# Cross-attention and a ternary feed-forward layer on one core: the same work in another order across five engines

## The chip, the core and the metric

The kernel runs on one core of a Trainium2 chip. A core has TensorE (PE in the rows, with its weight loads as PEld), VectorE (DVE), ScalarE (ACT), GpSimd (POOL) and SyncE (SP), which here issues most transfers. Each works through its own list of instructions in order; semaphores tie the lists together. The metric is the device time of one run in microseconds (us).

## The reference

```python
def xattn(q, latent_kv, Wq, Wkv_expand, Wout):        # 16 heads of 16, 64 keys
    k, v = split(latent_kv @ Wkv_expand.T)
    scores = einsum('bhqd,bhkd->bhqk', heads(q @ Wq.T), heads(k)) / sqrt(16)
    attn = softmax(where(causal, scores, finfo.min))
    return (attn @ heads(v)) @ Wout.T

def linear_bit(x, w, g):
    xn = g * x * rsqrt(mean(x * x) + 1e-8)
    scale = 127 / clip(max(abs(xn)), 1e-4)
    xq = clip(round(xn * scale), -128, 127) / scale
    s = mean(abs(w))
    return xq @ (round(tanh(w / (s + 1e-8))) * arctanh(s)).T

x = x + xattn(layernorm(x), ctx, Wq, Wkv, Wout)
x = x + linear_bit(silu(linear_bit(n, w1, g1)) * linear_bit(n, w2, g2), w3, g3)   # n = layernorm(x)
```

x is 8 batches of 256 tokens of 256 values; the context has 64 rows of 64 per batch; the hidden layer has 1024 columns. All inputs are float32.

## The kernel before, in words

The program has a prologue, seven **attention iterations** (j = 0 to 6) and sixteen **hidden tiles** (T = 0 to 15, two of 128 tokens per batch). The order of each engine's instructions is written out by hand in one function per engine.

Iteration j works on four batches at once. PE computes the scores of batch j+1 (L604), transposes the exponentials of batch j (L561), subtracts the row maxima of j+1 (L620), computes queries of j+2 (L585), applies the values of j (L652) and the output projection (L661). ScalarE copies the transposed exponentials out of PSUM (L825), widens and copies the reciprocals (L831, L837), takes the exponentials of j+1 (`probs`, L845), quantises tokens of batch j-2 (`q_x`, L868), copies queries (L820), and in j = 2 to 4 takes the tanh of a weight matrix. In j = 5 it loads the table for a logarithm and back (L909, L912). GpSimd builds the block-diagonal keys (L348) and values (L360), scales, the halved sums of the exponentials (L379), the variance factors (L385 to L390), the token scales (L394, L398, L403), and spreads the steps of an arctanh of three numbers over j = 3 to 6 (L437 to L464). It also issues the three transfers that turn the int16 weights into bf16 (L470). VectorE finishes the row sums (L1021), adds the residual (L1035), takes the maxima (L1002 to L1011), measures and centres the batch before (L1040 to L1060) and divides (L1029).

A batch's token scale goes through: `token_max` (DVE) to `token_scales` (POOL) to `token_recip` (DVE) to `token_quant_scales` (POOL) to `quantise` (ACT) to a transposing transfer on SP's queue (`tokens_T`). Before, the second half of this lies in the next iteration.

Hidden tile T: PE multiplies by w1 and w2 (`up`, L747), ScalarE takes silu (L923), DVE multiplies (`gated`, hh, L1155), GpSimd multiplies by g3 (`gained`, L522), ScalarE squares and sums (L929), GpSimd makes the bound (`scales`, L527 to L534), DVE takes the maximum of the tile before (L1167) and its scales (L1173 to L1178), ScalarE quantises (L941), SP transposes (`hidden_T`), PE multiplies by w3 (`down`, L780), DVE adds the residual (`finish`, L1185), SP stores. Batches 6 and 7 get their token scales among these tiles, and batch 7 finishes its attention there. The last two tiles are transposed on PE. `keep_warm` and `fill` are multiplications whose results nobody reads.

## Time and profile before

| | us |
|---|---|
| median of 2 runs | 174.98 |
| those runs | 173.26 and 176.7 |
| the profiled execution | 172.03 |
| span of its trace | 170.0 |
| busy in the span: PE, DVE, ACT, POOL | 142.6, 139.6, 132.6, 121.1 |

The shares (84%, 82%, 78%, 71%) are means over stages. "Busy" counts an instruction's own duration. In brackets behind a row of the timeline stands how long the engine had sat idle before it and what it waited for.

### The profile page before, as it was taken

The numbers are of one execution on the slowest core, as the hardware profiler recorded it, in microseconds if no ns is written. First come the engines' busy times: TensorE is split into PE (matmuls) and PEld (weight loads), VectorE is DVE, ScalarE is ACT, GpSimd is POOL, SyncE is SP. The second block draws the span as 40 slices with busy tenths as digits, with TensorE's granted clock in tenths as the row PEclk, the third lists the DMA queues.
The fourth block names the chain that finished last, engine by engine and source line by source line (L and its number), as shares of the span: only waits on it lengthen the run. The fifth ranks groups of instructions, "written<-read, shape, count | busy, mean of one in ns | idle before, by whom it ended". The sixth has DMA issues, their size and how long they took to land.

```text
span 170.0 us, 3059 instructions
## 1 busy us (share of the span) xinstructions
PE 142.6 (84%) x972; PEld 96.7 (57%) x972; DVE 139.6 (82%) x276; ACT 132.6 (78%) x195; POOL 121.1 (71%) x214
## 2 busy tenths in 40 slices
PE   7998989889899898995995979877799729798472
PEld 7875856747577476673672746445465315353451
DVE  0545887999979979769797788999988878999982
ACT  3024998585696996967999997989989996999770
POOL 8440926729266695888737879999999998999720
PEclk9999999999999999999999999999999999999998
DMA  5999995000003320330330030252745574445612
GB/s 155 289 356 397 370 369 196 0 6 2 0 2 66 123 51 11 127 62 7 117 64 4 0 62 8 53 110 43 152 107 120 112 169 94 94 93 129 149 47 81
DMA packets 31983, 18.67 MB, mean 110 GB/s; under 512 B 23840, under 2 KB 30304, under 8 KB 31968
## 3 DMA queue, kind: packets, MB, share of 16 engines
q1 hardware_dynamic: 30992, 16.39, 36.1%
q0 software_dynamic: 432, 1.57, 2.6%
q10 hardware_dynamic: 544, 0.52, 1.1%
q8 instruction: 8, 0.13, 0.3%
q14 instruction: 7, 0.06, 0.1%
HBM read 9.04 MB, written 2.10 MB: 66 GB/s over the span
## 4 chain that ended last, share of the span: by engine, by line
DVE 30%; PE 25%; POOL 23%; issue 10%; ACT 7%; DMA 3%; SPq 1%; POOLq 0%; DVEq 0%; ACTq 0%
POOL w_in L522 7%; DVE max_part L1002 7%; PE bank L585 7%; POOL half_sum L379 6%; DVE c_max L1167 5%; DVE hh L1155 5%; PE bank L661 3%; PE wide L604 3%; DMA hT<-q_h 3%; DVE row_sum L1021 3%; PE wide L565 2%; PE bank L652 2%; DVE y L1185 2%; POOL r_h L529 2%; DVE fb_bn L1040 2%
## 5 line engine op out<-in xcount | busy, mean ns | idle before, releaser
L522 POOL TENSOR_TENSOR w_in<-hh,g3b 128x1024 f32<-128x1024 f32 x15 | 35.4, 2362 | 0.5 <-DVE hh L1155 0.5
L747 PE MATMUL wide<-wT,xqT 128*128 128x512 bf16 x128 | 30.9, 379 | 2.7 <-DVE hh L1155 2.5
L379 POOL TENSOR_TENSOR half_sum<-probs 128x512 f32<-128x512 f32 x16 | 20.0, 1271 | 17.7 <-ACT probs L845 17.4
L825 ACT COPY probsT<-bank 128x512 f32<-128x512 f32 x32 | 17.3, 597 | 8.3 <-PE bank L561 8.2
L780 PE MATMUL bank<-wT,hT 128*128 128x256 bf16 x112 | 14.6, 273 | 8.7 <-DMA hT<-q_h 8.7
L747 PEld LDWEIGHTS wide<-wT,xqT 128*128 128x128 f16 x128 | 11.8, 98 | 16.0 <-DVE hh L1155 3.7
L1167 DVE TENSOR_REDUCE c_max<-w_in 128x1 f32<-128x1024 f32 x16 | 19.4, 1213 | 1.0 <-POOL w_in L522 0.9
L923 ACT ACTIVATE w_in<-wide,dq_x 128x1024 f32<-128x1024 f32 x16 | 17.6, 1099 | 2.8 <-PE wide L747 2.8
L1155 DVE TENSOR_TENSOR hh<-w_in,wide 128x1024 f32<-128x1024 f32 x16 | 19.3, 1209 | 0.5 <-PE wide L747 0.4
L1002 DVE TENSOR_REDUCE max_part<-wide 128x16 f32<-128x1024 f32 x16 | 18.7, 1212 | 0.9 <-PE wide L604 0.8
L929 ACT ACTIVATE sq_junk<-hh,root_x 128x1024 bf16<-128x1024 f32 x16 | 18.2, 1139 | 1.4 <-DVE hh L1155 1.4
L780 PEld LDWEIGHTS bank<-wT,hT 128*128 128x128 f16 x112 | 10.2, 98 | 15.0 <-DMA hT<-q_h 13.1
L845 ACT ACTIVATE probs<-wide,ln_rstd 128x1024 f32<-128x1024 f32 x16 | 17.0, 1114 | 1.2 <-PE wide L620 1.2
L585 PE MATMUL bank<-xT,wqT 128*128 128x256 f32 x64 | 17.6, 402 | 0.0
L941 ACT ACTIVATE q_h<-w_in,qs_h 128x1024 f16<-128x1024 f32 x14 | 16.0, 1144 | 1.3 <-DVE qs_h L1176 1.3
L661 PE MATMUL bank<-woutT,attnT 128*128 128x256 f32 x64 | 15.6, 386 | 0.8 <-DVE attnT L1029 0.8
L561 PE MATMUL bank<-ident,probs 128*128 128x128 f32 x128 | 15.8, 277 | 0.0
L604 PE MATMUL wide<-k_diag,qT 64*128 64x256 f32 x128 | 15.8, 378 | 0.0
L561 PEld LDWEIGHTS bank<-ident,probs 128*128 128x128 f32 x128 | 13.8, 141 | 2.8 <-issue 2.3
L1021 DVE TENSOR_REDUCE row_sum<-half_sum 128x32 f32<-128x1024 f32 x8 | 9.7, 1216 | 5.8 <-POOL half_sum L379 5.7
L585 PEld LDWEIGHTS bank<-xT,wqT 128*128 128x128 f32 x64 | 11.0, 189 | 5.4 <-issue 4.5
L661 PEld LDWEIGHTS bank<-woutT,attnT 128*128 128x128 f32 x64 | 11.5, 190 | 3.7 <-DVE attnT L1029 2.2
(142 smaller groups left out, 294.3 us busy)
## 6 DMA issues: line engine op xcount, KB each, us to landing
out<-y SPq DMA_DIRECT2D x16, 128.0 KB, 2.0
wT<-w_int POOLq DMA_DIRECT2D x3, 512.0 KB, 3.0
w_in<-in_w1T SPq DMA_DIRECT2D x1, 1024.0 KB, 7.9
xT<-in_xT SPq DMA_DIRECT2D x1, 1024.0 KB, 12.1
x_sb<-in_x SPq DMA_DIRECT2D x1, 1024.0 KB, 13.6
w_in<-in_w2T SPq DMA_DIRECT2D x1, 1024.0 KB, 15.8
w_in<-in_w3T SPq DMA_DIRECT2D x1, 1024.0 KB, 15.2
x_sb<-in_x SPq DMA_DIRECT2D x2, 256.0 KB, 5.4
```

The source lines that it names most:

```text
L379: last = g.tensor_tensor(out=half_sum[:, t, :, :], in0=e[:, :, 0, :], in1=e[:, :, 1, :], op=ALU.add)
L522: g.tensor_tensor(out=c_h[:, t, :], in0=hh[:, t, :], in1=g3b[:], op=ALU.mult).then_inc(c_ready, 1)
L561: return nc.tensor.matmul(out, in_, ident[0:n, 0:n], is_transpose=True, start=True, stop=True)
L585: last = nc.tensor.matmul(bank5[:, oc * S:(oc + 1) * S], wqT[:, kc, oc * P:(oc + 1) * P], xT[:, kc, b * S:(b + 1) * S], start=(kc == 0), s ...
L604: last = nc.tensor.matmul(wide[:, n:n + PR * SK], qT[rows, c, t * P:(t + 1) * P], k_diag[rows, b % 2, c, :, :], start=(t == 1 and c == 0), ...
L661: last = nc.tensor.matmul(bank4[:, t * D:(t + 1) * D], attnT[:, c, t * P:(t + 1) * P], woutT[:, c, :], start=(c == 0), stop=(c == DC - 1))
L747: last = nc.tensor.matmul(wide[:, (w * 2 + n) * 512:(w * 2 + n + 1) * 512], xqT[:, T, w * DC + c, :], wT[:, cols:cols + 512], start=(c == ...
L780: last = nc.tensor.matmul(down_bank(T), h, w_cols[:, n, :], start=(n == 0), stop=(n == HC - 1))
L929: a.activation(sq_junk[:, t, :], hh[:, t, :], ACT.Square, scale=root_x[:, b, t, 1:2], accum_out=sum_sq[:, t:t + 1]).then_inc(sq_ready, 1)
L1002: v.tensor_reduce(out=max_part[:, 2 * t:2 * t + 2, 0, :], in_=by_head(wide, t).rearrange("p (g n) k -> p g n k", g=2), op=ALU.max, axis=AX ...
L1155: v.tensor_tensor(hh[:, t, :], gate[:, t, :], wide[:, H:2 * H], ALU.mult).then_inc(hh_ready, 1)
L1167: v.tensor_reduce(out=c_max[:, t:t + 1], in_=c_h[:, t, :], op=ALU.max, axis=AX.X, apply_absolute_value=True).then_inc(cm_ready, 1)
```

## The change

- **Token scales** of batch j-1 stay within iteration j: POOL's `factor` moves ahead of the halved sums, `token_scales` stands between the two halves, and DVE makes both the reciprocal and the quantising scale (`token_quant_scales`); POOL loses `fb_127a` and `qs_x`. ScalarE quantises at the end of iteration j instead of in the middle of j+1.
- **Weight steps**: the arctanh series, its range test and the two later `norm` calls stand in other iterations.
- **Transition**: the first `up` is issued inside iteration 6; silu, quantising and copies are reordered; DVE centres batch 6 before the first `gated`; the end of batch 7's attention moves from tiles 0 and 1 to tiles 1 to 3, and its scales to tiles 3 to 7; its token transfer stands ahead of `hidden_T(9)` instead of `hidden_T(6)`, and is quantised half by half.
- **Prologue**: two fillers less, the first two value products later. **Last tile**: the multiplication by g3 is shared, 5/8 of the columns on POOL and 3/8 on DVE. **Fillers** among the tiles: 3 instead of 21.

POOL, from the end of iteration 4 into iteration 5. `half_sum` are the halved sums, `fb_*` the factors, `um_x` and `m_x` the token scales, `w_tmp` the arctanh, `ln_*` the norm. Before:

```order
L448 TENSOR_TENSOR w_tmp<-w_tmp,w_s 128x3
L379 TENSOR_TENSOR half_sum<-probs 128x512 x2
L385 TENSOR_SCALAR fb_ve<-fb_mv 128x2
L388 TENSOR_TENSOR fb_a<-fb_ve,neg_half 128x2
L390 TENSOR_SCALAR fb_127a<-fb_a 128x2
L394 TENSOR_TENSOR um_x<-u_max,fb_a 128x4
L398 TENSOR_SCALAR m_x<-um_x 128x4
L368 TENSOR_SCALAR ln_ve<-ln_mv 128x4
L370 TENSOR_TENSOR ln_rstd<-ln_ve,neg_half 128x4
L348 TENSOR_TENSOR k_diag<-kT,head_in 128x512
L360 TENSOR_TENSOR v_pair<-v_all,key_half 128x256
L403 TENSOR_TENSOR qs_x<-rm_x,fb_127a 128x4
```

The whole of iteration 4 on POOL now, from its second instruction:

```order
L370 TENSOR_TENSOR v_pair<-v_all,key_half 128x256
L469 DMA wT<-w_int 128x2048
L378 TENSOR_SCALAR ln_ve<-ln_mv 128x4
L380 TENSOR_TENSOR ln_rstd<-ln_ve,neg_half 128x4
L438 TENSOR_TENSOR w_tmp<-w_tmp 128x3
L439 TENSOR_SCALAR w_tmp<-w_tmp 128x3
L394 TENSOR_SCALAR fb_ve<-fb_mv 128x2
L397 TENSOR_TENSOR fb_a<-fb_ve,neg_half 128x2
L389 TENSOR_TENSOR half_sum<-probs 128x512
L402 TENSOR_TENSOR um_x<-u_max,fb_a 128x4
L406 TENSOR_SCALAR m_x<-um_x 128x4
L389 TENSOR_TENSOR half_sum<-probs 128x512
```

Two of seven series instructions are left here, the norm and the factor stand ahead of the halved sums, and two small instructions between their halves.

ScalarE, iteration 5, from the exponentials of batch 6 to the first copies of iteration 6. Before:

```order
L845 ACTIVATE probs<-wide,ln_rstd 128x1024 x2
L868 ACTIVATE q_x<-u,qs_x 128x256 x4
L820 COPY qT<-bank 128x512
L909 ACT_TABLE_LOAD
L909 ACTIVATE w_ln<-w_s 128x3
L910 ACTIVATE w_ln<-w_s 128x3
L912 ACT_TABLE_LOAD
L912 ACTIVATE warm_exp<-ln_rstd 128x1
L825 COPY probsT<-bank 128x4x128 x2
```

And now:

```order
L848 ACTIVATE probs<-wide,ln_rstd 128x1024 x2
L823 COPY qT<-bank 128x512
L909 ACT_TABLE_LOAD
L909 ACTIVATE w_ln<-w_s 128x3
L910 ACTIVATE w_ln<-w_s 128x3
L912 ACT_TABLE_LOAD
L912 ACTIVATE warm_exp<-ln_rstd 128x1
L870 ACTIVATE q_x<-u,qs_x 128x256 x4
L828 COPY probsT<-bank 128x4x128 x2
```

The four quantising instructions moved from ahead of the query copy to directly ahead of the copies of the transposed exponentials.

VectorE, from the last row sum into tile 1, now (`hh` is `gated`, `u` the centring, `u_max` the token maximum, `c_max` the hidden maximum):

```order
L1025 TENSOR_REDUCE row_sum<-half_sum 128x32
L1028 RECIPROCAL recip<-row_sum 128x32
L1039 TENSOR_TENSOR x_sb<-bank,x_sb 128x512
L1044 BN_STATS fb_bn<-x_sb 128x6 x2
L1049 BN_AGGR fb_mv<-fb_bn 128x2 x2
L1057 SCALAR_TENSOR_TENSOR u<-x_sb,fb_mv,g 128x512 x2
L1164 TENSOR_TENSOR hh<-w_in,wide 128x1024
L1064 TENSOR_REDUCE u_max<-u 128x4
```

Before, the first `hh` stood directly behind the `x_sb` row, and `attnT` of batch 7 between `u` and `u_max`.

The diff, cut to what the text speaks of (indentation shortened):

```diff
@@ -291,9 +301,9 @@
-        if T == 2:
+        if T == 3:
...
-        if T == 6:
+        if T == 9:
@@ -371,14 +381,13 @@
-    def half_sums(b):
-        need(pool, sums_ready, b)
-        for t in range(TB):
-            need(pool, probs_ready, 2 * b + t + 1)
-            e = probs[:, t, :].rearrange("p (n h k) -> p n h k", h=2, k=SK // 2)
-            last = g.tensor_tensor(out=half_sum[:, t, :, :], in0=e[:, :, 0, :], in1=e[:, :, 1, :],
-                                   op=ALU.add)
-        last.then_inc(half_ready, 1)
+    def half_sums(b, t):
+        if t == 0:
+            need(pool, sums_ready, b)
+        need(pool, probs_ready, 2 * b + t + 1)
+        e = probs[:, t, :].rearrange("p (n h k) -> p n h k", h=2, k=SK // 2)
+        g.tensor_tensor(out=half_sum[:, t, :, :], in0=e[:, :, 0, :], in1=e[:, :, 1, :],
+                        op=ALU.add).then_inc(half_ready, 1)
@@ -386,23 +395,15 @@
-        need(pool, b_a, b + 1)
-        g.tensor_scalar(fb_127a[:, b, :], fb_a[:, b, :], 127 * HALF_STEP, None, ALU.mult).then_inc(b_127a, 1)
...
+        need(pool, b_a, b + 1)
...
-    def token_quant_scales(b):
-        need(pool, b_127a, b + 1)
-        need(pool, rmx_ready, b + 1)
-        g.tensor_tensor(out=qs_x[:, b, :, :], in0=rm_x[:, b, :, :],
-                        in1=fb_127a[:, b, :].unsqueeze(2).to_broadcast([P, TB, 2]),
-                        op=ALU.mult).then_inc(qsx_ready, 1)
@@ -444,10 +445,8 @@
-        series((5, 3, 1))
+        series((3, 1))
...
-    def series_range():
@@ -488,29 +488,27 @@
-        if j >= 2:
-            token_quant_scales(j - 2)
...
+        if j == 1:
+            norm(2, 4)
...
+            norm(6, 2)
+            series((5,))
+        if j == 5:
...
-        if j == 5:
-            series_range()
...
-        half_sums(j + 1)
-        if j == B - 2:
...
+        half_sums(j + 1, 0)
+        if j >= 1:
...
-        if j == 0:
-            norm(2, 4)
-        if j == 4:
-            norm(6, 2)
+        half_sums(j + 1, 1)
@@ -519,7 +517,9 @@
-        g.tensor_tensor(out=c_h[:, t, :], in0=hh[:, t, :], in1=g3b[:], op=ALU.mult).then_inc(c_ready, 1)
+        cols = slice(0, SPLIT if last_tile(T) else H)
+        g.tensor_tensor(out=c_h[:, t, cols], in0=hh[:, t, cols], in1=g3b[:, cols],
+                        op=ALU.mult).then_inc(c_ready, 1)
@@ -535,25 +535,21 @@
-    token_quant_scales(5)
...
-        if not last_tile(T):
-            gained(T, t)
-        if T == 1:
+        gained(T, t)
+        if T == 0:
...
-        if T == 2:
-            token_quant_scales(6)
-            product_scales(6, 1)
-        if T == 3:
+        if T == 4:
...
-        if T == 4:
+        if T == 6:
...
-        if T == 6:
-            token_quant_scales(7)
+        if T == 7:
...
+        if T == 0:
+            product_scales(6, 1)
@@ -670,14 +669,11 @@
-    keep_warm(2)
...
-    value_of(0)
-    value_of(1)
@@ -693,6 +689,8 @@
+    value_of(0)
+    value_of(1)
@@ -730,24 +746,12 @@
+        if j == B - 2:
+            up(0, 0)
...
-    def up(T, w):
-        if w == 0:
-            need(pe, xqT_landed[T // TB % 2], 16 * (T // TB // 2 + 1))
-            need(pe, gate_ready, T)
-        else:
-            need(pe, hh_ready, T)
-        for n in range(H // 512):
-            for c in range(DC):
-                cols = w * WN + c * H + n * 512
-                last = nc.tensor.matmul(wide[:, (w * 2 + n) * 512:(w * 2 + n + 1) * 512],
-                                        xqT[:, T, w * DC + c, :], wT[:, cols:cols + 512],
-                                        start=(c == 0), stop=(c == DC - 1))
-        last.then_inc((up1_done, up2_done)[w], 1)
@@ -780,26 +786,23 @@
-    for i in range(3):
-        pe.wait_ge(tern_ld[i], 16)
-    need(pe, probs_ready, 2 * B)
-    up(0, 0)
...
+    up(1, 0)
...
-    up(1, 0)
-    weigh(7)
...
-        if 1 <= T < 8:
-            fill(3)
+        if 2 <= T < 5:
+            fill(1)
...
-        if T == 0:
-            project(7)
+        if T == 1:
+            weigh(7)
...
+        if T == 2:
+            project(7)
@@ -910,6 +910,9 @@
+        if 1 <= j < B - 2:
+            quantise(j - 1, 0)
+            quantise(j - 1, 1)
@@ -949,25 +952,26 @@
+    quantise(5, 0)
+    quantise(5, 1)
...
+    silu(1, 1, 0)
...
+    square(0, 0, 0)
...
-    square(0, 0, 0)
-    silu(1, 1, 0)
-    quantise(5)
...
-        if T == 3:
-            quantise(6)
-        if T == 7:
-            quantise(7)
...
+        if T in (2, 3):
+            quantise(6, T - 2)
+        if T in (8, 9):
+            quantise(7, T - 8)
@@ -1060,9 +1064,14 @@
-    def token_recip(b):
+    def token_quant_scales(b):
...
+        need(dve, b_a, b + 1)
+        need(dve, rmx_ready, b + 1)
+        v.scalar_tensor_tensor(out=qs_x[:, b, :, :], in0=rm_x[:, b, :, :], scalar=127 * HALF_STEP,
+                               in1=fb_a[:, b, :].unsqueeze(2).to_broadcast([P, TB, 2]), op0=ALU.mult,
+                               op1=ALU.mult).then_inc(qsx_ready, 1)
@@ -1132,6 +1139,8 @@
+        if j >= 1:
+            token_quant_scales(j - 1)
@@ -1157,13 +1166,13 @@
-        v.tensor_tensor(c_h[:, t, :], hh[:, t, :], g3b[:], ALU.mult).then_inc(last_c_ready, 1)
+        v.tensor_tensor(c_h[:, t, SPLIT:H], hh[:, t, SPLIT:H], g3b[:, SPLIT:H],
+                        ALU.mult).then_inc(last_c_ready, 1)
...
-        else:
-            need(dve, c_ready, T + 1)
+        need(dve, c_ready, T + 1)
@@ -1194,42 +1203,41 @@
-    gated(0, 0)
-    token_recip(5)
...
-    divide(7)
+    gated(0, 0)
...
-        if T == 1:
+        if T == 2:
+            divide(7)
+        if T == 3:
...
-            measure_sum(7)
...
-        if T == 1:
-            aggregate_sum(7)
-        if T == 2:
-            token_recip(6)
-        if live_tile(T - 1):
...
-        if T == 2:
+        if T == 1:
+            token_quant_scales(6)
+        if T == 3:
+            measure_sum(7)
+            aggregate_sum(7)
+        if T == 4:
...
-        if T == 3:
+        if T == 5:
...
+        if T == 7:
+            token_quant_scales(7)
...
-        if T == 5:
-            token_recip(7)
```

## Rows read from the trace of the kernel before

**Rows 1.** Busy us (count) of PE, PEld, DVE, ACT, POOL by stretch; clock, DMA, GB/s.
```profile
42.07:52.99 10.92, 10.22 (x79) 7.39 (x77) 9.56 (x20) 9.13 (x14) 5.94 (x11) 1.00 0.11 21
...
102.17:138.74 36.57, 29.25 (x174) 17.36 (x170) 33.78 (x60) 33.37 (x49) 34.03 (x53) 1.00 0.44 92
138.74:156.39 17.65, 14.90 (x90) 8.45 (x91) 15.90 (x31) 15.88 (x21) 16.38 (x21) 1.00 0.49 109
```

**Rows 2.** Timeline, iteration 2 into 3: start us, us, engine line [idle before].
```profile
46.88 2.12 ACT L845 ACTIVATE probs<-wide,ln_rstd 128x1024 f32<-128x1024 f32 x2
...
48.14 2.51 POOL L379 TENSOR_TENSOR half_sum<-probs 128x512 f32<-128x512 f32 x2 [2.83 <-ACT probs L845]
...
50.68 1.22 DVE L1021 TENSOR_REDUCE row_sum<-half_sum 128x32 f32<-128x1024 f32 x1 [0.35 <-POOL half_sum L379]
...
52.02 0.20 POOL L394 TENSOR_TENSOR um_x<-u_max,fb_a 128x4 f32<-128x4 f32 x1
...
52.62 1.04 POOL L348 TENSOR_TENSOR k_diag<-kT,head_in 128x512 f32<-128x512 f32 x1
...
52.99 2.35 DVE L1002 TENSOR_REDUCE max_part<-wide 128x16 f32<-128x1024 f32 x2 [0.16 <-PE wide L604]
...
56.72 0.19 DVE L1017 COPY maxT<-bank 128x64 f32<-128x64 f32 x1
...
57.80 2.13 ACT L845 ACTIVATE probs<-wide,ln_rstd 128x1024 f32<-128x1024 f32 x2
```

**Rows 3.** Timeline of iteration 4 into 5.
```profile
68.60 2.12 ACT L845 ACTIVATE probs<-wide,ln_rstd 128x1024 f32<-128x1024 f32 x2
...
71.08 2.51 POOL L379 TENSOR_TENSOR half_sum<-probs 128x512 f32<-128x512 f32 x2
...
73.62 1.22 DVE L1021 TENSOR_REDUCE row_sum<-half_sum 128x32 f32<-128x1024 f32 x1 [2.25 <-POOL half_sum L379]
...
80.49 2.12 ACT L845 ACTIVATE probs<-wide,ln_rstd 128x1024 f32<-128x1024 f32 x2 [0.22 <-PE wide L620]
```

**Rows 4.** Timeline of iteration 5, ScalarE and the queries it copies.
```profile
82.43 1.13 PE L585 MATMUL bank<-xT,wqT 128*128 128x256 f32 x4
82.50 1.70 ACT L868 ACTIVATE q_x<-u,qs_x 128x256 f16<-128x256 f32 x4
...
84.68 1.28 ACT L909 ACT_TABLE_LOAD   x1
...
87.98 1.07 ACT L825 COPY probsT<-bank 128x512 f32<-128x512 f32 x2 [0.18 <-PE bank L561]
...
91.35 2.12 ACT L845 ACTIVATE probs<-wide,ln_rstd 128x1024 f32<-128x1024 f32 x2
```

**Rows 5.** Timeline of the prologue.
```profile
5.45 0.61 PE L565 MATMUL wide<-ones 128*128 128x128 f32 x4
...
19.22 1.22 DVE L1021 TENSOR_REDUCE row_sum<-half_sum 128x32 f32<-128x1024 f32 x1 [0.39 <-POOL half_sum L379]
```

**Rows 6.** Timeline of the transition to the tiles.
```profile
95.39 1.22 DVE L1021 TENSOR_REDUCE row_sum<-half_sum 128x32 f32<-128x1024 f32 x1 [0.85 <-POOL half_sum L379]
...
102.17 2.37 POOL L522 TENSOR_TENSOR w_in<-hh,g3b 128x1024 f32<-128x1024 f32 x1
```

**Rows 7.** Timeline: POOL's `gained` of tiles 10 and 14.
```profile
142.67 2.37 POOL L522 TENSOR_TENSOR w_in<-hh,g3b 128x1024 f32<-128x1024 f32 x1 [0.46 <-DVE hh L1155]
...
156.39 2.36 POOL L522 TENSOR_TENSOR w_in<-hh,g3b 128x1024 f32<-128x1024 f32 x1
```

**Rows 8.** The chain that ended last, at the hidden transfer behind batch 7's tokens.
```profile
134.41 4.89 DMA hT<-q_h
```

**Rows 9.** Timeline of the last tile, VectorE.
```profile
160.80 1.21 DVE L1160 TENSOR_TENSOR w_in<-hh,g3b 128x1024 f32<-128x1024 f32 x1
162.04 1.22 DVE L1167 TENSOR_REDUCE c_max<-w_in 128x1 f32<-128x1024 f32 x1
```

**Rows 10.** One line of POOL: duration ns min/median/max, first and last start.
```profile
L529 POOL TENSOR_TENSOR r_h<-ms_h,neg_half x16: 555/569/1646, 104.9 to 160.8; 128x1 f32<-128x1 f32 x16
```

62 lines of the change are left out of this document (42 added, 20 removed).

## The prediction, as put on record

> **What bounds the kernel now.** I read first the busy times by stretch, then the timeline of one attention iteration, then the transition and the hidden tiles, and last the chain of waits.
>
> Among the tiles three engines are nearly full: of 36.57 us, POOL works 34.03, DVE 33.78 and ScalarE 33.37 [rows 1]. POOL's `gained` goes from 142.67 (tile 10) to 156.39 (tile 14) [rows 7], 3.43 us a tile, with an idle gap of only 0.46 us ahead of tile 10. From 138.74 to 156.39 POOL is still the fullest, 16.38 of 17.65 us against 15.90 and 15.88 [rows 1]. So POOL sets the pace. Gained(0) starts at 102.17 [rows 6] and gained(14) at 156.39: 54.2 us for 14 tiles, of which 14 x 3.43 = 48.0 is the bare pace. The other 6.2 are batch 6's and 7's token scales on POOL, its waits and that gap.
>
> An attention iteration takes 10.92 us, with PE busy for 10.22 [rows 1]. In [rows 2] exponentials start at 46.88, POOL's halved sums at 48.14, the row sum at 50.68 (3.80 behind the exponentials), the maxima at 52.99, the copy of the maxima at 56.72, the next exponentials at 57.80. POOL idles 2.83 us ahead of the sums, DVE waits 0.35 for them and 0.16 for PE. Two loops have nearly the same length here: one through PE and ScalarE's copies, and one through POOL's sums and DVE. In iteration 4 the second is late: the sums start at 71.08, 2.48 us behind the exponentials at 68.60 (1.26 in [rows 2]), DVE waits 2.25 us, and the next exponentials come after 11.89 us [rows 3]. That is the series and the weight steps on POOL.
>
> **The change, part by part.** Minus is faster.
>
> *Prologue, -0.35.* Two fillers of PE (0.61 us) [rows 5] and two value products leave the path to the first exponentials, about 1.1 us. The value products are still ahead of the scores of batch 1 on PE, and DVE's copies of values wait for them. The first row sum at 19.22 had waited 0.39 us for POOL [rows 5]; that is what DVE can use before its own queue stops it. Bounds: 0 (PE's queue gives nothing back) and -0.85 (the whole path up to the maxima). I take 0.35, near the idle time that the row shows.
>
> *Token scales between the halves.* They cost 0.60 us on POOL (`um_x` at 52.02 to the next instruction at 52.62) [rows 2], so each row sum comes 4.40 us behind the exponentials instead of 3.80. From row sum to maxima is 2.31 us in [rows 2], of which 0.16 is PE's and some of it the residual; unhindered it is 2.07. From there to the exponentials is 4.81, of which about 0.4 is slack (copy at 56.72, done 56.91, the subtraction 0.24 later and 0.45 to the exponentials gives 57.6), and 0.08 goes with the reciprocal that leaves this place. DVE's loop becomes 4.40 + 2.07 + 4.34 = 10.8 us, just under the 10.92 of the other loop. **So it costs nothing in iterations 2 and 5, but its cover is only 0.1 us thick.** In iterations 1 and 3 DVE has a `measure` (about 1 us, four small instructions) behind the new wait for POOL, so the row sum slips to 4.65: +0.2 and +0.25. The factor now runs ahead of the sums, in POOL's idle 2.83 us [rows 2] (a small instruction and a power, about 1 us by the 0.20 of [rows 2] and the 0.57 of a power [rows 10]); beside DVE's centring it can stretch as the longest power did [rows 10], which still fits. Bounds of this part: 0, and +0.6 in each of six iterations, +3.6. I take +0.45.
>
> *Weight steps, -0.95.* With two series instructions instead of seven in iteration 4, and norm and factor done before the exponentials, POOL is free in time even though the norm (a small instruction and a wider power, an estimated 1.4 us) comes ahead of the sums. The iteration falls from 11.89 to about 10.95. Bounds: 0 and -1.1.
>
> *Quantising at the iteration's end, +1.0.* In iterations 1 to 4 the four `q_x` (1.70 us [rows 4]) fill the idle time that ScalarE had ahead of the copies. In iteration 5 they don't: the two `q_x` quartets used to fill the wait for the queries (PE computes the second half from 82.43, ScalarE quantises from 82.50, tables load from 84.68, the copies start at 87.98 after 0.18 idle) [rows 4]. Now the queries are waited for, the tables start about 0.5 earlier, end 3.1 later, and then come 1.7 us of quantising ahead of the copies. Measured from the exponentials: 3.1 + 0.6 + 3.1 + 1.7 = 8.5 instead of 7.5 us. The copies carry the transposes and thus the last exponentials (91.35 [rows 4]). Bounds: 0 and +1.5.
>
> Up to the last exponentials: -0.35 + 0.45 - 0.95 + 1.0 = +0.15.
>
> *Transition, +0.15.* The last row sum moves from 95.39 [rows 6] to about 96.7, since the token scales of batch 5 between the halves wait for a token maximum that DVE makes after the division. From it: reciprocal, residual, measure and centring 4.5 us, then `gated(0)` 1.2 us, so gained(0) starts at 102.4 or 102.5 instead of 102.17. Silu(0) is ready 1.4 us earlier, but DVE asks for it last, so that gains nothing. Together with the +0.15 above POOL begins its tiles 0.3 later. Bounds: -1.5 (all of silu's lead) and +1.0.
>
> *Tiles 0 to 14, -0.6.* POOL's extras are now token scales twice (0.60 each [rows 2]), product scales twice (three small instructions at the same 0.30, 0.9) and a factor (about 1.1), 4.1 us. DVE keeps batch 7's attention and scales, 5.6 us against 4.4 among the tiles before, because division and quantising scales came in; by my schedule it makes POOL wait 1.2 us in tiles 5 and 6, and the centring of batch 7 collides with `gained(4)` or `factor(7)` for 0.3. 4.1 + 1.5 = 5.6 instead of 6.2. The hidden transfer that landed after 4.89 us [rows 8] now has batch 7's tokens a tile ahead of it, which takes away the 0.46 us gap, counted in the 6.2. The 18 fillers hid in PE's idle time and give nothing. Bounds: -2.1 (no wait at all) and +1.5.
>
> *Last tile, -0.75.* DVE's g3 product (160.80) took 1.21 us, the maximum followed at 162.04 [rows 9]. Now DVE does 3/8, 0.45 us, and POOL 5/8, 1.5 us, from 159.3. POOL's power that started beside DVE's product, at 160.8, took 1.65 us, the median of the sixteen is 0.57 [rows 10], so two such products do not run side by side: I let DVE's part follow POOL's, and the maximum starts at 161.3. Bounds: -1.2 (side by side) and +0.3. This agrees with the Trainium skill, SBUF: State Buffer, "Who interferes with whom": a DVE instruction with two SBUF inputs and a POOL instruction that reads SBUF exclude one another, and the first to start keeps the port pair. That is why the rows give a stretched power; without the rule the side-by-side end would be as good.
>
> Sum: 0.3 - 0.6 - 0.75 = -1.05, span 169.0, profiled execution 172.03 - 1.05 = 171.0. The three times of before are 172.03, 173.26 and 176.7, mean 174.0, 1.0 below the shown median. I take that mean as the level: **173.0 us**.
>
> **Rivals.**
>
> *A, faster: -5.0.* The price of the token scales is hidden everywhere (0), the prologue gives 0.85, the quantising of iteration 5 finds cover (0), iteration 4 gives 0.95, and among the tiles POOL waits for nobody (-2.1, with the +0.15 at the start), last tile -1.2: -5.0 us, 169.0. For it: the three full engines of [rows 1] lose their stalls together, and every one of my DVE waits is a guess of some tenths. Against: the table loads of [rows 4] have no other cover. Half of these would pass 2% already. Chance 0.30.
>
> *B, slower: +4.* The wait for `token_scales` decides. If the row sum comes later than 4.5 us behind the exponentials, DVE's loop is the longest in every iteration; with +0.6 in six of them (+3.6), iteration 5 +1.0, iteration 4 -0.95, prologue -0.35, the tiles +1.5 because DVE holds batch 7's work in tiles 3 to 5, last tile -0.75: +4.05, 178.0. For it: the 0.1 us of cover, and PE busy 10.22 of 10.92 [rows 1], which leaves no time to catch up. Against: DVE's idle 0.35 and 0.16 [rows 2]. Chance 0.12.
>
> *C, slower: the clock.* All rows have the granted clock at 1.00 [rows 1], which is 2.4 GHz. With 18 fillers less, PE's work of about 3 us a tile would take nearly 6 at 1.2 GHz, 2.5 us more than POOL's pace, some 10 us over four tiles. Against: the tiles from 138.74 on had no filler before and stayed at 1.00 [rows 1]; by the schedule no gap in PE is above 1.5 us. Chance 0.03. The Trainium skill, TensorE: Matmul & The Clock Gate, Part 1, says that idleness brings the half clock and so speaks for fillers; the rows of the filler-less tiles speak against a loss here.
>
> That the change does nothing is excluded: the orders of POOL, ScalarE and DVE differ as shown.
>
> **Numbers.** A change of 2% (3.5 us) is about what a measurement of this kernel can tell from none. My own sum has chance 0.55 and lies within it. Faster 0.30, same 0.55, slower 0.15. The range takes in A at its end, the scatter of the runs, and B to a third of its way: 168.5 to 177.0. The forecast's own range is 170.5 to 175.5.
>
> **What would show it.** Right: row sums 4.4 us behind the exponentials; iteration 4 at 11 us; ScalarE late for the copies in iteration 5, with PE idle ahead of the reciprocals' transposes; gained(0) at or after 102.17; PE's clock at 1.00; POOL 3.43 us a tile from tile 8 on and no gap at tile 10; the last maximum's start 0.7 earlier against gained(14). Wrong: iterations longer than 11 us everywhere (B), gained(0) well before 101.5 or gained(14) under 14 x 3.43 + 4.5 us behind it (A), a clock under 1.00 among the tiles (C).

## The result: no faster, and the attention iterations are where it went

The changed kernel takes 175.28 us (median of 27 runs, 173.74 to 180.34). The ratio to the kernel before, on the same chip, is **1.0142, interval 1.0105 to 1.0179**: 1.4% or about 2.4 us slower, where 1.05 us faster was forecast. The kernel before has a median of 175.38 in the same session because 16 of its 26 runs lie some 3 us above its shortest ones (172.2 to 173.4); the ratios in this text leave such runs of either kernel out, which is why they tell more than two medians.

The page of the changed kernel's profiled execution (175.08 us), its busy times, clock row and the chain that ended last:

```profile
span 173.1 us, 2993 instructions
...
PE 141.2 (82%) x932; PEld 92.4 (53%) x932; DVE 146.1 (84%) x284; ACT 133.0 (77%) x195; POOL 121.3 (70%) x199
...
PEclk9999999999999999999998799999999999999999
...
DVE 48%; PE 18%; issue 12%; POOL 10%; ACT 9%; DMA 2%; DVEq 0%; POOLq 0%; ACTq 0%
```

The span is 3.1 us longer than before's 170.0. DVE is busy 6.5 us longer (139.6 before) and carries 48% of the chain (30% before). The list of its instructions by line and form has one new group that accounts for it (busy us, mean ns, idle before):

```profile
L1072 DVE SCALAR_TENSOR_TENSOR qs_x<-rm_x,fb_a 128x4 f32<-128x4 f32 x8 | 7.7, 962 | 0.9
```

Eight instructions on four numbers a partition take 7.7 us, 0.96 us each.

I lay the two traces side by side by the marks of the prediction: start of the exponentials of each batch, gained(0), gained(14), last maximum.

| stretch | before | after | difference | forecast |
|---|---|---|---|---|
| start to exponentials of batch 1 | 24.83 | 24.93 | +0.10 | -0.35 |
| iteration 0 | 11.19 | 11.19 | 0 | 0 |
| iterations 1, 2, 3 | 10.86, 10.92, 10.80 | 11.74, 11.67, 11.64 | +2.47 | +0.45 |
| iteration 4 | 11.89 | 10.95 | -0.94 | -0.95 |
| iteration 5 | 10.86 | 11.66 | +0.80 | +1.0 |
| last exponentials to gained(0) | 10.82 | 11.93 | +1.11 | +0.15 |
| gained(0) to gained(14) | 54.22 | 54.00 | -0.22 | -0.6 |
| gained(14) to the last maximum | 5.65 | 5.40 | -0.25 | -0.75 |

An iteration is counted here from one batch's exponentials to the next batch's. The miss is 4.1 us in all (+3.07 for -1.05); half of it, 2.0, is in iterations 1 to 3. This is iteration 2 in the changed kernel (timeline: start, us, engine, line, [idle before]); it answers to [rows 2]:

```profile
47.86 2.12 ACT L848 ACTIVATE probs<-wide,ln_rstd 128x1024 f32<-128x1024 f32 x2
...
49.26 1.27 POOL L389 TENSOR_TENSOR half_sum<-probs 128x512 f32<-128x512 f32 x1
...
50.49 0.20 POOL L402 TENSOR_TENSOR um_x<-u_max,fb_a 128x4 f32<-128x4 f32 x1
...
51.04 0.18 DVE L1069 RECIPROCAL rm_x<-m_x 128x4 f32<-128x4 f32 x1 [0.41 <-POOL m_x L406]
51.08 1.27 POOL L389 TENSOR_TENSOR half_sum<-probs 128x512 f32<-128x512 f32 x1
51.33 1.04 DVE L1072 SCALAR_TENSOR_TENSOR qs_x<-rm_x,fb_a 128x4 f32<-128x4 f32 x1
...
52.57 1.19 DVE L1025 TENSOR_REDUCE row_sum<-half_sum 128x32 f32<-128x1024 f32 x1
52.69 2.00 ACT L862 ACTIVATE w_int<-w_in,w_inv 128x2048 int16<-128x2048 f32 x1 [1.13 <-DVE w_inv L1081]
...
54.61 2.34 DVE L1006 TENSOR_REDUCE max_part<-wide 128x16 f32<-128x1024 f32 x2
...
59.53 1.12 ACT L848 ACTIVATE probs<-wide,ln_rstd 128x1024 f32<-128x1024 f32 x1
```

`qs_x`, four numbers a partition, takes **1.04 us**. It ends at 52.37; POOL's half sum, begun at 51.08, ends at 52.35. Behind it the small instructions for the weights and the row sum come late, and ScalarE's tanh waits 1.13 us. The row sum starts 4.71 behind the exponentials (3.80 in [rows 2]). In iterations 1 and 3 the late row sum is the whole delay (it starts 5.36 and 5.25 behind the exponentials, and the next exponentials follow 6.4 us later, less than the 7.1 and 6.5 before). In iteration 2 ScalarE adds to it: its copies come late behind the tanh, PE waits 0.69 us for them, and the next exponentials follow the copy of the maxima after 1.27 us instead of 0.69. The same instruction stands in the transition, which answers to [rows 6]:

```profile
97.92 0.20 POOL L402 TENSOR_TENSOR um_x<-u_max,fb_a 128x4 f32<-128x4 f32 x1 [1.61 <-DVE u_max L1064]
...
98.53 1.26 POOL L389 TENSOR_TENSOR half_sum<-probs 128x512 f32<-128x512 f32 x1
98.78 1.04 DVE L1072 SCALAR_TENSOR_TENSOR qs_x<-rm_x,fb_a 128x4 f32<-128x4 f32 x1
...
99.83 1.22 DVE L1025 TENSOR_REDUCE row_sum<-half_sum 128x32 f32<-128x1024 f32 x1
```

But in tile 1, where it starts 0.02 us ahead of POOL's product, it is over at once:

```profile
110.51 0.16 DVE L1072 SCALAR_TENSOR_TENSOR qs_x<-rm_x,fb_a 128x4 f32<-128x4 f32 x1
110.53 2.37 POOL L521 TENSOR_TENSOR w_in<-hh,g3b 128x1024 f32<-128x1024 f32 x1
```

**Theory L**: `qs_x` needs something that POOL's running instruction holds until its end. Rivals: the place of the token scales between the half sums costs by itself (O), or the instruction is slow by itself (N).

### The profile page after: what moved, and what is told of

Read it like the earlier page. It is cut to its first block, busy times and chain, and to the rows that moved or that the text cites. A ratio compares the mean times of both kernels' runs of the same rounds, so it can differ in the third digit from the quotient of the medians.

```text
span 173.1 us, 2993 instructions
## 1 busy us (share of the span) xinstructions
PE 141.2 (82%) x932; PEld 92.4 (53%) x932; DVE 146.1 (84%) x284; ACT 133.0 (77%) x195; POOL 121.3 (70%) x199
## 4 chain that ended last, share of the span: by engine, by line
DVE 48%; PE 18%; issue 12%; POOL 10%; ACT 9%; DMA 2%; DVEq 0%; POOLq 0%; ACTq 0%
DVE c_max L1176 9%; DVE hh L1164 8%; DVE max_part L1006 5%; PE bank L581 4%; DVE row_sum L1025 3%; DVE qs_x L1072 3%; DVE y L1194 3%; POOL w_in L521 3%; ACT probsT L828 3%; DVE fb_bn L1044 2%; PE bank L651 2%; DMA out<-y 2%; PE wide L561 2%; POOL fb_a L397 2%; PE bank L569 2%
## 5 line engine op out<-in xcount | busy, mean ns | idle before, releaser
L718 PE MATMUL wide<-wT,xqT 128*128 128x512 bf16 x128 | 32.3, 386 | 9.4 <-DVE hh L1164 7.9
L521 POOL TENSOR_TENSOR w_in<-hh,g3b 128x1024 f32<-128x1024 f32 (+1 forms) x16 | 37.0, 2313 | 1.6 <-DVE hh L1164 1.4
L389 POOL TENSOR_TENSOR half_sum<-probs 128x512 f32<-128x512 f32 x16 | 20.2, 1267 | 10.8 <-ACT probs L848 10.3
L718 PEld LDWEIGHTS wide<-wT,xqT 128*128 128x128 f16 x128 | 11.3, 98 | 25.5 <-DVE hh L1164 10.4
L394 POOL TENSOR_SCALAR fb_ve<-fb_mv 128x2 f32<-128x2 f32 x8 | 5.5, 687 | 18.6 <-DVE fb_mv L1049 18.5
L557 PE MATMUL bank<-ident,probs 128*128 128x128 f32 x128 | 16.4, 277 | 1.0 <-ACT probsT L828 1.0
L786 PEld LDWEIGHTS bank<-wT,hT 128*128 128x128 f16 x112 | 10.2, 98 | 11.5 <-DMA hT<-q_h 9.7
L870 ACT ACTIVATE q_x<-u,qs_x 128x256 f16<-128x256 f32 x32 | 13.7, 495 | 1.0 <-DVE qs_x L1072 1.0
```

Source lines behind the costliest of these rows:

```text
L389: g.tensor_tensor(out=half_sum[:, t, :, :], in0=e[:, :, 0, :], in1=e[:, :, 1, :], op=ALU.add).then_inc(half_ready, 1)
L521: g.tensor_tensor(out=c_h[:, t, cols], in0=hh[:, t, cols], in1=g3b[:, cols], op=ALU.mult).then_inc(c_ready, 1)
L557: return nc.tensor.matmul(out, in_, ident[0:n, 0:n], is_transpose=True, start=True, stop=True)
L718: last = nc.tensor.matmul(wide[:, (w * 2 + n) * 512:(w * 2 + n + 1) * 512], xqT[:, T, w * DC + c, :], wT[:, cols:cols + 512], start=(c == ...
L786: last = nc.tensor.matmul(down_bank(T), h, w_cols[:, n, :], start=(n == 0), stop=(n == HC - 1))
```

## The experiments

**1. Two two-column instructions.** All kernels are the change unless said otherwise. A ratio is the time against that of the kernel before in the same session and on the same chip, with its 95% interval.

```diff
-v.scalar_tensor_tensor(out=qs_x[:, b, :, :], in0=rm_x[:, b, :, :], ...)
+for t in range(TB):
+    last = v.tensor_scalar(qs_x[:, b, t, :], rm_x[:, b, t, :], 127 * HALF_STEP, fb_a[:, b, t:t + 1], ALU.mult, ALU.mult)
```

> The changed kernel, with DVE's quantising scale (qs_x, a scalar_tensor_tensor whose two inputs both lie in SBUF, 1.04 us in the changed kernel's trace) made by two tensor_scalar instructions, one per 128 tokens, that take the factor as a per-partition scalar. Theory L (lock): the instruction runs 1.04 us only because POOL's halved sum runs beside it and both need SBUF inputs through one door. Then each of the two new ones takes about 0.2 us, the row sums of iterations 1 and 3 come 0.7 to 0.8 us earlier against their exponentials, tanh in iteration 2 starts 0.8 earlier, and the kernel gains 2 to 2.5 us against the changed kernel, ending level with the kernel before (ratio to before 0.995 to 1.003). Rival W (wait): the price is the place of the token scales between the halves (0.6 us per iteration) whatever DVE runs; then the gain is under 0.7 us and the ratio stays at 1.010 to 1.014.

Ratio 1.0549 (1.0321 to 1.0778). The expectation (0.995 to 1.003) fell. The timeline of iteration 2:

```profile
52.42 1.27 POOL L389 TENSOR_TENSOR half_sum<-probs 128x512 f32<-128x512 f32 x1
52.66 2.05 DVE L1073 TENSOR_SCALAR qs_x<-rm_x,fb_a 128x2 f32<-128x2 f32 x2
53.64 1.04 POOL L358 TENSOR_TENSOR k_diag<-kT,head_in 128x512 f32<-128x512 f32 x1
```

The pair ends at 54.71, with `k_diag` at 54.68: the first waited for the half sum, the second for POOL's next instruction. The block is per POOL instruction, and two short instructions can be caught twice. Theory L as it was put down had expected this form not to wait; it stands only if a two-column tensor_scalar is held as well, which experiments 7 and 8 test.

**2. The same, token scales behind both half sums**, `token_quant_scales` behind the row sum.

```diff
 half_sums(j + 1, 0)
-if j >= 1: token_scales(j - 1)
 half_sums(j + 1, 1)
+if j >= 1: token_scales(j - 1)
@@ VectorE
-if j >= 1: token_quant_scales(j - 1)
...
 sums(j + 1)
+if j >= 1: token_quant_scales(j - 1)
```

> As e1, and token_scales stand behind both halves of the halved sums on POOL, the reciprocal and the quantising scale behind the row sums on DVE, so that nothing stands between exponentials and row sum. Theory L with the slack I had forecast (0.1 us of cover): the 0.6 us between the halves is hidden in most iterations once the lock is gone, so e2 gains at most 1 us on e1 (mostly in iterations 1 and 3 and ahead of the first hidden tile). Rival W: e2 gains 2.5 us or more on e1, 0.4 to 0.6 in each of six iterations.

Ratio 1.0196 (1.0122 to 1.0271). gained(0) came at 102.41, almost as in the kernel before. Then the tiles lost it. Batch 6's pair was held for 2.60 us in tile 1, DVE later stood 1.93 us at batch 7's projection, and from gained(3) to gained(4) it took 6.80 us instead of the change's 3.67 (timeline):

```profile
107.21 2.60 DVE L1073 TENSOR_SCALAR qs_x<-rm_x,fb_a 128x2 f32<-128x2 f32 x2
107.24 2.35 POOL L521 TENSOR_TENSOR w_in<-hh,g3b 128x1024 f32<-128x1024 f32 x1
...
121.26 2.36 POOL L521 TENSOR_TENSOR w_in<-hh,g3b 128x1024 f32<-128x1024 f32 x1 [2.85 <-DVE hh L1165]
```

**3. As 1, and batch 4 quantised in iteration 6.**

```diff
 a.activation(warm_silu[:], ln_rstd[:, 0, 0:1], ACT.Silu)
+quantise(4, 0); quantise(4, 1)
-if 1 <= j < B - 2:
+if 1 <= j < B - 3:
     quantise(j - 1, 0)
```

> As e1, and batch 4 is quantised in iteration 6 behind the last exponentials (where the kernel before had it) instead of ahead of the copies of iteration 6. Theory: iteration 5 is bound by ScalarE (copies start without idle time, PE waits 0.61 and 0.82 us for them), so it falls from 11.7 to about 10.9 us and the kernel gains 0.5 to 0.9 us on e1. Rival: DVE's path through the row sum ends at the same time, and the gain is under 0.2 us.

Ratio 1.0475 (1.0328 to 1.0622), not to be told from experiment 1. Inconclusive, repeated below without the blocked pair.

**4. Fillers in the transition**, six ahead of the transposed maxima of iteration 6 and four behind their subtraction.

```diff
+if j == B - 2: fill_high(6)
 maxima_T(j + 1)
...
 subtract_maxima(j + 1)
+if j == B - 2: fill_high(4)     # 128x128 of ones into a free part of bank5
```

> The changed kernel with ten extra filler multiplications on PE in iteration 6, six ahead of the transposed maxima and four behind the subtraction. Theory C (clock): the half clock of the changed kernel's profile (0.50 from 94 to 96 us, 0.65 to 98) comes from PE's idle time before it; with fillers it stays at 1.00 and the value product takes 1.07 instead of 1.93 us, the first up 1.03 instead of 1.76: 0.9 to 1.6 us less. Rival: that stretch is a whim of some executions, or the time is hidden by DVE's and POOL's path, and the gain is under 0.3 us.

Ratio 1.0144 (1.0080 to 1.0208), as the change. Windows (length, then us busy of PE, PEld, DVE, ACT, POOL with counts, granted clock, DMA share, GB/s), the change first, then with fillers:

```profile
94.00:96.00 2.00, 1.97 (x17) 0.78 (x18) 0.00 (x0) 1.98 (x3) 1.45 (x2) 0.50 0.03 8
96.00:98.00 2.00, 2.00 (x7) 1.09 (x7) 1.82 (x2) 1.72 (x3) 0.39 (x2) 0.65 0.00 0
```

```profile
94.00:96.00 2.00, 2.00 (x24) 1.29 (x26) 0.77 (x2) 2.00 (x3) 0.58 (x1) 1.00 0.00 0
```

The change had PE at 0.50 of its clock (1.2 GHz) for some 3 us, with DVE idle for 2.10 us ahead of `attnT`; the fillers brought back 1.00 (2.4 GHz). The transition fell by 0.28 us (11.65 for 11.93) and iteration 5 rose by 0.30 (11.96 for 11.66), where the fillers stand. The clock is worth at most 0.3 us there, as the rival had it.

**5. Four one-column instructions.** Only the form of `qs_x` differs from the change:

```diff
+for t in range(TB):
+    for w in range(2):
+        last = v.tensor_scalar(qs_x[:, b, t, w:w + 1], rm_x[:, b, t, w:w + 1], 127 * HALF_STEP, fb_a[:, b, t:t + 1], ALU.mult, ALU.mult)
```

> The change as it is, but qs_x is made by four tensor_scalar instructions of one column each (rm_x's column, the constant, fb_a's column as the scalar) in place of the one scalar_tensor_tensor of 128x4. Theory L (a DVE instruction of that form waits for the end of POOL's running instruction, a one-column tensor_scalar does not): in the attention iterations the four together take 0.5 to 0.8 us and none over 0.3, the row sums of iterations 1 and 3 start about 0.5 us earlier after the exponentials than in the change (5.25 us), and the ratio to the kernel before is 1.000 to 1.008. Rival O (what costs is the token scales' place between the two half sums, and the factor stretched beside the centring; DVE's instruction only fills a wait): the row sums stay where they are, ratio 1.011 to 1.016.

Ratio **1.0007 (0.9972 to 1.0042)**: 1.35% or 2.3 us less than the change, more instructions and less time. The same place as above:

```profile
51.09 1.27 POOL L389 TENSOR_TENSOR half_sum<-probs 128x512 f32<-128x512 f32 x1
51.33 0.58 DVE L1074 TENSOR_SCALAR qs_x<-rm_x,fb_a 128x1 f32<-128x1 f32 x4
...
52.39 1.22 DVE L1025 TENSOR_REDUCE row_sum<-half_sum 128x32 f32<-128x1024 f32 x1 [0.21 <-POOL half_sum L389]
```

The four take 0.58 us, 0.46 less, and iterations 1 to 3 take 11.28, 11.19 and 11.17 us: 0.46, 0.48 and 0.47 less. The transition takes 11.08, 0.85 less. Rival O had expected 1.011 and more. (The span of this trace, 172.8, is hardly below the change's 173.1: PE waits 2.75 us for a hidden transfer ahead of 151.76, which the change's trace doesn't have. It lies outside the stretches compared here.)

**6. `qs_x` back on POOL**, behind the second half sum, `fb_127a` again behind the factor.

```diff
 half_sums(j + 1, 1)
+if j >= 1: g.tensor_tensor(out=qs_x[:, b], in0=rm_x[:, b], in1=fb_127a, op=ALU.mult)   # b = j - 1
@@ VectorE
-v.scalar_tensor_tensor(out=qs_x[:, b, :, :], ...)
```

> The change, but the last instruction of the token scales, qs_x, is back on POOL as before (with fb_127a ahead of it), behind the second half sum of the same iteration; DVE keeps only the reciprocal. Theory L: DVE goes from the reciprocal straight to what stood behind qs_x, about 1 us earlier; POOL takes 0.2 us more for fb_127a ahead of the first half sum; ScalarE gets qs_x 0.3 us behind the second half sum, at the time of its copies. Ratio to the kernel before 1.000 to 1.010. Rival O: ratio 1.011 to 1.018, with the iterations 1, 2 and 3 still 11.6 us and more.

Ratio 1.0034 (0.9988 to 1.0080). No small DVE instruction of this form stands beside the half sums any more, and most of the loss is gone: iterations 1 to 3 take 11.25, 11.24 and 11.28 us, the transition 11.06.

**7 and 8. Which forms wait?** In the kernel before, each of the tiles 3 to 13 (then 2 to 14) gets two tiny DVE instructions, a one-column control and a form under test, with unused results. The first version placed them ahead of the maximum, the second behind it.

```diff
 gated(T, t)
+probe(T)              # first version
...
 hidden_max(T - 1, 1 - t)
+probe(T)              # second version
```

> The kernel before, with two tiny DVE instructions added in each of the tiles 3 to 13, between the gating product and the maximum of the tile before, while POOL runs its 2.35 us product with the gain: first a one-column tensor_scalar (the control), then one form under test: one-column and two-column and four-column tensor_scalar with constants, two- and four-column with a column as the scalar, scalar_tensor_tensor of 1 and of 4, tensor_tensor of 4 and of 1, reciprocal of 4, copy of 2. All operands are in SBUF; their results are not used. Theory L: the control takes about 0.2 us throughout, and forms that wait for POOL's instruction take 1.9 to 2.3 us, at least scalar_tensor_tensor of 4, tensor_tensor of 4 and the two-column tensor_scalar with a column as the scalar. Rival N (these instructions are slow by themselves or by their broadcast operand, about 1.0 us): every form takes at most 1.1 us here, or the same as in a stretch without POOL.

> The kernel before with the two tiny DVE instructions of the first forms test in the tiles 2 to 14, but behind the maximum of the tile before, where POOL's 2.35 us product has already begun (in the first test ten of the eleven forms were over before POOL's product began or as it ended; only the four-column tensor_scalar with a column as scalar ran beside all of it, and took 2.42 us). Theory L: the control stays near 0.2 us, and scalar_tensor_tensor of 4, tensor_tensor of 4 and the tensor_scalars of 2 and 4 columns take the 0.8 to 1.6 us that POOL's product still has to go; of scalar_tensor_tensor of 1, tensor_tensor of 1, reciprocal of 4 and copy of 2 this run decides. Rival N: only the one form of four columns with a column as scalar is long, all others stay at 0.15 to 0.3 us.

In the first run ten of the eleven forms were over before a POOL product began, or stood at or behind the end of one, and took 0.14 to 0.27 us, for example:

```profile
140.12 0.16 DVE L1220 TENSOR_TENSOR tiny<-rm_x,fb_a 128x4 f32<-128x4 f32 x1
153.03 0.16 DVE L1226 COPY tiny<-rm_x 128x2 f32<-128x2 f32 x1
```

Only one ran beside a whole product (tensor_scalar of four with a column as scalar): 2.42 us. It is recorded as starting 0.03 us ahead of that product, as `qs_x` in tile 1 was by 0.02, so starts so close together don't tell which of the two will wait. In the second run each stood inside the product. Rows of its timeline; POOL's product of the third row's tile ran from 122.82 to 125.17:

```profile
113.44 1.35 DVE L1208 SCALAR_TENSOR_TENSOR tiny<-rm_x,fb_a 128x2 f32<-128x2 f32 x1
118.99 0.14 DVE L1212 TENSOR_SCALAR tiny<-rm_x 128x1 f32<-128x1 f32 x1
123.44 1.75 DVE L1214 TENSOR_SCALAR tiny<-rm_x 128x2 f32<-128x2 f32 x1
137.27 0.20 DVE L1206 TENSOR_SCALAR tiny<-rm_x,fb_a 128x1 f32<-128x1 f32 x1
137.39 1.29 DVE L1220 SCALAR_TENSOR_TENSOR tiny<-rm_x,fb_a 128x1 f32<-128x1 f32 x1
150.97 1.29 DVE L1226 TENSOR_TENSOR tiny<-rm_x,fb_a 128x1 f32<-128x1 f32 x1
155.45 0.17 DVE L1228 RECIPROCAL tiny<-rm_x 128x4 f32<-128x4 f32 x1
158.78 1.39 DVE L1230 COPY tiny<-rm_x 128x2 f32<-128x2 f32 x1
```

Forms with two SBUF tiles wait even for one column. Tensor_scalars (float32) wait from two columns on, and so does a copy of two columns (one column wasn't tried); a one-column tensor_scalar and a reciprocal of four don't wait (0.14 to 0.21 us). That a mere copy waits was a surprise. Each form stood there once; six more of two to four columns took 1.28 to 1.30 us. Rival N is out: the same instructions are short in the first run and long in the second. This agrees with the Trainium skill, SBUF: State Buffer, "Who interferes with whom", which names copy, cast and tensor_scalar in two-port modes and two SBUF inputs in any form.

**9. The weight steps alone**, in the kernel before.

```diff
+if j == 1: norm(2, 4)
 if j == 3: series_start()
-if j == 4: series_end()
-if j == 5: series_range()
+if j == 4: norm(6, 2); series((5,))
+if j == 5: series_end()
...
-if j == 0: norm(2, 4)
-if j == 4: norm(6, 2)
```

> The kernel before, with one part of the change alone: the atanh steps and the norms of batches 2 to 7 on POOL in the change's slots (norm(2, 4) in iteration 1, norm(6, 2) and the step for 5 in iteration 4, the rest in iteration 5). The forecast of the record: iteration 4 falls from 11.89 to about 10.95 us, nothing else moves, total -0.95 us, ratio 0.9945. The rival: what iteration 4 gives is taken back by iteration 5 or at the transition (POOL's steps are only moved), ratio 0.998 to 1.001.

Ratio 1.0038 (0.9978 to 1.0098): no gain. In its trace iteration 4 falls by 0.56 us (11.33), iteration 5 rises by 0.38 (11.24) and the transition by 0.19 (11.01). All of it was given back, as the rival had it.

**10. The best arrangement found**: the four one-column instructions of experiment 5 in the order of experiment 2.

> The change with qs_x as four one-column tensor_scalars, and with the token scales behind both half sums on POOL and their last instructions behind the row sum on DVE. The trace of the two-column version of this order had the gated product of tile 0 at 102.41 us (before 102.17, change 105.71) and then lost 2.3 us where a blocked pair of instructions stood in tile 2. Theory L: that loss goes, the start of tile 0's product stays near 102.4, the tiles take 0.4 us less than before and the last tile 0.5 less: ratio 0.993 to 0.999. Rival O (ScalarE's quantising at the iteration's end is then the bound and the order gives nothing): the same as with four one-column instructions alone, ratio 0.999 to 1.003.

Ratio **0.9974 (0.9925 to 1.0023)**, median 172.33 us. It beats the change (which was at 1.0142); against the kernel before it isn't told apart. Transition 10.45 us.

**11. As 10, batch 4 quantised in iteration 6**: the diff of experiment 3 on top.

> The same, and ScalarE quantises batch 4 in iteration 6 behind the last exponentials instead of at the end of iteration 5. Iteration 5 is the one that the change lengthened by 0.8 us with no idle time on ScalarE. If that is so: iteration 5 takes 11.1 us instead of 11.5, tile 0's product starts about 0.5 us earlier, ratio 0.989 to 0.996. Rival: ScalarE has the same work before tile 0's first gate either way (the gate waits behind 1.7 us more of quantising), so the start of tile 0's product is unchanged and the ratio that of the run above.

Ratio 1.0162 (1.0065 to 1.0259), worse. Iteration 5 fell to 10.99 us, so ScalarE's 1.7 us was its price. But then (timeline):

```profile
99.89 1.71 ACT L870 ACTIVATE q_x<-u,qs_x 128x256 f16<-128x256 f32 x4 [2.17 <-DMA xqT<-q_x]
```

Batch 5's quantising waits for the transfer of batch 4, with the copies of batch 7 queued behind it: 6.3 us from gained(0) to gained(1) instead of 4.8. Neither side had named this wait. Another 1.5 us go between gained(3) and gained(4) (5.12 for 3.65), which wasn't followed up.

**12. The split last tile alone**, in the kernel before: the hunks of the change that share the last product between POOL and DVE.

> The kernel before, with the last tile's product split between POOL (640 columns) and DVE (384) and nothing else. Forecast of the record: 0.75 us earlier at the end. What the change's trace shows: DVE's part falls from 1.21 to 0.69 us, so the last maximum comes 2.48 instead of 3.00 us behind the one before it: 0.5 us, ratio 0.997. If POOL's part were the later one, nothing or a loss: ratio 1.000 or more.

Its four runs give no ratio. In the trace the last maximum comes 5.42 us behind gained(14), against 5.65 unsplit and 5.40 in the change: -0.23, not the 0.5 expected. The two parts (timeline):

```profile
163.04 1.54 POOL L525 TENSOR_TENSOR w_in<-hh,g3b 128x640 f32<-128x640 f32 x1
...
164.13 0.86 DVE L1163 TENSOR_TENSOR w_in<-hh,g3b 128x384 f32<-128x384 f32 x1
165.03 1.22 DVE L1170 TENSOR_REDUCE c_max<-w_in 128x1 f32<-128x1024 f32 x1
```

DVE's part ends at 164.99, 0.41 us behind the end of POOL's at 164.58. In the change it began 0.15 us later against gained(14), took 0.69 us and again ended 0.41 behind POOL's. It doesn't run beside POOL's part, it waits for its end.

**13 and 14. Quantising in its old places**, from 10 (13), and the token scales between the half sums again (14).

```diff
 exponentials(j + 1)
+if j >= 2: quantise(j - 2, 0); quantise(j - 2, 1)
...
-if 1 <= j < B - 2: quantise(j - 1, 0); quantise(j - 1, 1)
@@ transition
-quantise(5, 0); quantise(5, 1)
...
 recip_T_copy(7)
+quantise(5, 0); quantise(5, 1)
```

> The change with four one-column instructions for qs_x and the token scales behind both half sums (run e10), and with ScalarE quantising batches 0 to 5 where the kernel before did it: behind the next iteration's exponentials, batch 5 among tile 0's work. With e10 the iterations 1 to 3 still take 0.92 us more than before and iteration 5 0.7 more. Theory Q (ScalarE's quantising at the iteration's end holds the copies back, in iterations 1 to 3 as well, since it waits for DVE's qs_x): iterations 1 to 5 take 10.85 to 11.0 us each, tile 0's product starts about 1.5 us earlier than in e10, ratio to the kernel before 0.985 to 0.993. Rival D (the extra 0.46 us of DVE ahead of the residual and the maxima is the price): iterations 1 to 3 stay at 11.1 to 11.2, only iteration 5 falls, ratio 0.992 to 0.998. Rival X (as in the run with batch 4 alone moved: the next quantising waits for a token transfer): a wait of ScalarE for a transfer ahead of quantising, tile 1's product late, ratio 1.000 or more.

> The same, but with the token scales between the two half sums as in the change, so it stands to the run before as the kernel with one-column instructions (e5) to e10. If the order of the half sums costs what the record forecast (row sum 0.6 us later, 0.1 us of cover, a measure behind it in iterations 1 and 3): 0.4 to 0.6 us more in all than the run before, ratio 0.3% higher. If both loops have slack once the quantising is gone, no difference; if DVE's loop is then the longest everywhere, 0.4 us more in each iteration, 2 us, ratio 1.2% higher.

Ratios 0.9991 (0.9952 to 1.0030) and 1.0034 (1.0007 to 1.0062). Iteration 5 fell from 11.55 to 11.06 us, iterations 1 to 3 hardly: 33.36 us in sum against 33.50. So the quantising is the price of iteration 5 alone. What it gives there the tiles of 13 take back (54.65 us for 53.75 in 10; from gained(3) to gained(4) 4.62 for 3.65).

Iterations 1 to 5 together take 55.55 and 55.54 us: **between the half sums or behind them makes no difference there**. Between them (14) the row sums of iterations 1 to 3 come 4.87, 4.52 and 4.83 us behind the exponentials and the maxima 2.0 behind the row sum; behind them (13) it is 3.9 and 2.84, since DVE's small instructions now stand in that gap. In the transition the place between the halves costs 0.5 us (10.56 and 11.07). Neither place is free: iterations 1 to 3 take 11.26, 11.06 and 11.22 us in 14, 0.96 more in sum than in the kernel before.

**15. DVE's small instructions behind the maxima**, from 13.

```diff
 split_maxima(j + 1)
+if j >= 2: token_quant_scales(j - 2)
...
 sums(j + 1)
-if j >= 1: token_quant_scales(j - 1)
+if j == B - 2: token_quant_scales(5)
```

> The run with the quantising in its old places and the token scales behind the half sums (e13), and DVE's reciprocal and four one-column instructions of batches 0 to 4 moved from behind the row sum to behind the maxima of the next iteration, where the kernel before had its reciprocal. Theory D (0.6 to 0.7 us of small DVE instructions between the row sum and the maxima, 2.84 us there against 2.31 before, make DVE's loop 11.1 us long): the row sum is followed by the maxima after 2.3 us and iterations 1 to 5 take 10.9 to 11.0 us, 0.7 to 1.0 us less in all, ratio 0.991 to 0.997. Rival F (POOL's factor, stretched to 0.7 and 1.1 us beside the centring ahead of the half sums, sets the row sum): iterations stay at 11.1, ratio 0.997 to 1.001.

Ratio 1.0049 (1.0010 to 1.0089). The first half of theory D holds: in iteration 2 the maxima follow the row sum after 2.32 us instead of 2.84. But the iterations take 11.18 to 11.39 us, since the same work now delays the copy of the maxima (4.44 us behind the maxima instead of 3.66). Moving it doesn't free DVE of it.

**16. Token scales and quantising of batches 0 to 5 as before, all else as in the change** (but `qs_x` of batches 6 and 7 is on POOL too). ScalarE's part is that of 13.

```diff
-if j >= 1: factor(j - 1)
 half_sums(j + 1, 0)
-if j >= 1: token_scales(j - 1)
 half_sums(j + 1, 1)
+if j >= 1: factor(j - 1); token_scales(j - 1)
@@ POOL, ahead of ternary
+if j >= 2: token_quant_scales(j - 2)     # qs_x on POOL, the reciprocal on DVE as before
```

> The change with its weight steps, prologue, transition, tiles, fillers and split last tile, but the token scales and the quantising of batches 0 to 5 as in the kernel before: factor and token scales behind both half sums, the reciprocal on DVE behind the next maxima, qs_x on POOL in the next iteration. What is left of the change. By the iterations of the runs so far: 1 to 4 at 10.9 us, 5 at about 11.1, transition 10.5 to 10.8, the tiles 0 to 0.4 us less, the last tile 0.5 less: ratio 0.990 to 0.996, faster than both kernels. Rival F expects this one alone below 0.997, theory D expects it and the run above together.

Ratio 1.0028 (0.9994 to 1.0063). Iterations 1 to 3 are back at 10.86, 10.92 and 10.83 us, which puts the remainder on the moved block. But POOL, which works in order, waits 2.52 us for the last reciprocal ahead of `qs_x`, with the end of the arctanh behind it. The last row sum starts 5.38 us behind its exponentials (3.90 in 13) and the transition takes 11.89 instead of the expected 10.5 to 10.8; iterations 4 and 5 take 11.34 and 11.23 instead of 10.9 and 11.1. The expected ratio (0.990 to 0.996) was missed for that.

**17. That block for batches 0 and 1 alone, from 10**: experiment 16's diff with `j in (1, 2)` for the first part and `j in (2, 3)` for the second.

> The kernel with four one-column instructions and the token scales behind both half sums (e10), and for batches 0 and 1 alone the kernel before's arrangement: factor and token scales behind the half sums, the reciprocal behind the next maxima, qs_x on POOL and the quantising in the next iteration. If the remainder is the sum of the moved steps' prices in each iteration and nothing else: iterations 1 and 2 fall to 10.86 and 10.92 us as in the kernel before, iterations 3 to 6 stay at e10's 11.16, 11.14 and 11.55 us, 0.5 us less in all than e10, ratio 0.991 to 0.998. If the boundary costs (iteration 3 has both arrangements: two reciprocals, and POOL waits for one ahead of its weight steps), iteration 3 takes 11.5 us or more and the ratio is that of e10 or above.

Ratio 1.0072 (1.0018 to 1.0125). Iterations 1 and 2 take 10.86 and 10.92 as said, so the price is local. The expectation's second branch came, iteration 3 at 11.5 us or more: it took 12.70, and iteration 4 took 12.27 instead of 11.14. POOL, with the scales of two batches and the weight steps in one iteration, is late, and ScalarE then waits 1.61 us for `qs_x`:

```profile
63.19 1.22 DVE L1043 TENSOR_REDUCE row_sum<-half_sum 128x32 f32<-128x1024 f32 x1 [1.75 <-POOL half_sum L390]
```

## Why the prediction was wrong

**The step that failed is "Token scales between the halves, +0.45".** It priced what POOL does there (0.60 us) and had, in the iterations, no term for the new DVE instruction `qs_x`: DVE's loop of 10.8 us, with 0.1 of cover, was added up as if that instruction cost nothing. The measured price is +2.47 us in iterations 1 to 3. 1.41 of it is `qs_x` held by the half sum (experiment 5). 0.10 goes with the quantising's place (experiment 14 against 5). The last 0.96 (14 against the kernel before) is the moved block itself, forecast at 0.45. That part was right in kind and too small: the row sums of iterations 1 and 3 slip to 4.87 and 4.83 in 14 where 4.65 was forecast, and that of iteration 2 to 4.52 where 4.40 was. 0.75 us goes when the whole block is moved back (experiment 16 against 13).

The prediction held what it needed: in *Last tile* it says that a DVE product and a POOL product don't run side by side, and cites the Trainium skill's rule for it. It did not put the same question to the one DVE instruction with two SBUF inputs that the change adds, which the order places directly behind the release of a POOL instruction of 1.27 us.

**The cover of 0.1 us.** Right as a warning; rival B's mechanism, the row sum more than 4.5 us behind the exponentials (4.71 to 5.36 in iterations 1 to 3), is what happened, in three iterations instead of six and with another cause than the rival named: it had no held instruction.

**Transition, +0.15.** Measured +1.11. 0.85 of it goes with the form of `qs_x` (experiment 5), which holds the last row sum at 99.83; up to 0.28 is the clock (experiment 4). The part that I had reasoned out, the place of the scales, costs 0.51 (14 against 13) to 0.63 (5 against 10), more than forecast. The rest of the new order gives back 0.37: experiment 10's transition takes 10.45 us against 10.82 before.

**Weight steps, -0.95.** Right for this kernel, -0.94. It was no property of the weight steps: alone they give 0.56 us and lose it again in iteration 5 and the transition (experiment 9).

**Quantising, +1.0.** Right in place and cause, 0.80; 0.5 of it goes when the quantising does (experiments 13 and 11).

**Prologue, -0.35.** The first exponentials came 0.76 us earlier; the second batch's came 0.10 later (10.18 us to the next instead of 9.32, in every trace with the new prologue but experiment 3's, which has 13.55). On DVE half of the lead survives, as forecast: the copy of the second maxima starts at 23.42 instead of 23.81. ScalarE takes it back. Its first copy of values starts 0.11 us later than before (18.06), since PE computes the values later:

```profile
18.17 0.58 ACT L888 COPY v_all<-bank 128x512 f32<-128x512 f32 x1 [0.93 <-PE bank L569]
```

The later ScalarE instructions stay 0.1 us late, and the exponentials stand behind them in the same list. The prediction followed DVE's queue and not ScalarE's. This is read from the two traces; the part wasn't tested alone.

**Tiles, -0.6.** -0.22 in the change and -0.47 in experiment 10. It was near in its parts too. By the distances from one `gained` to the next, less the pace of 3.43, the token and product scales cost 2.76 us (3.0 forecast), the factor of batch 7 1.87 (1.4 with the collision), the wait for DVE 0.85 (1.2); 0.5 at gained(4) and gained(11) was not foreseen.

**Last tile, -0.75.** The mechanism was right (DVE's part follows POOL's). The size was off since POOL's part starts 3.41 us behind gained(14) (163.12 and 159.71), behind the bound of the tile before; I had it at 2.9. The rows of the change:

```profile
162.63 1.21 DVE L1176 TENSOR_REDUCE c_max<-w_in 128x1 f32<-128x1024 f32 x1
...
163.12 1.54 POOL L521 TENSOR_TENSOR w_in<-hh,g3b 128x640 f32<-128x640 f32 x1
...
164.38 0.69 DVE L1169 TENSOR_TENSOR w_in<-hh,g3b 128x384 f32<-128x384 f32 x1
...
165.11 1.22 DVE L1176 TENSOR_REDUCE c_max<-w_in 128x1 f32<-128x1024 f32 x1
```

**Rival C, the clock.** It fell, though not among the tiles but in the transition, and cost little.

**What the moved block costs DVE.** The traces of the kernel before and of experiment 13 show where its price lies. Each iteration is cut at the row sum, the maxima, the copy of the maxima and the next exponentials (us, before and 13):

| iteration | to the row sum | to the maxima | to their copy | to the exponentials |
|---|---|---|---|---|
| 1 | 3.80, 3.90 | 2.25, 2.84 | 3.73, 3.66 | 1.08, 0.70 |
| 2 | 3.80, 3.93 | 2.31, 2.84 | 3.73, 3.66 | 1.08, 0.70 |
| 3 | 4.32, 3.93 | 2.07, 2.84 | 3.72, 3.66 | 0.69, 0.70 |

In iterations 1 and 2 the row sum is 0.1 us late, which leaves no more than that for POOL's stretched factor. DVE's reciprocal and four one-column instructions add 0.5 to 0.6, and 0.38 us of slack ahead of the exponentials is used up. In iteration 3 the row sum comes 0.39 earlier and DVE's instructions add 0.77. So the price is mostly DVE's own time, on the loop that had 0.1 us of cover by the forecast and 0.4 by these rows.

What stays open: why iteration 4 gained 0.94 in the change where the weight steps alone gave 0.56, and what experiment 11 loses between gained(3) and gained(4).

## What to carry to other kernels

When an instruction moves between GpSimd and VectorE, ask first which large instruction of the other engine runs at that moment, and whether the form takes two SBUF tiles or, as a copy or tensor_scalar, more than one column: then it costs the rest of that instruction (here 1.04 us for four numbers), and several in a row can be caught several times. Four one-column instructions at 0.58 us beat one at 1.04. And a gain read from one iteration's stall should be followed through the next stages before it is counted: here -0.56 became nothing two stages later.

## What the runs showed of the hardware

- A DVE copy of two float32 columns waited for POOL's product as a two-input form does (1.39 us; 0.16 with no product beside it), while a reciprocal of four took 0.17 under the product.
- A tensor_scalar of two columns waited 1.75 us where the one-column control just ahead of it, under the same product, took 0.20.
- It works the other way round too: beside DVE's centring POOL's `fb_ve` took 0.75 us instead of 0.20 and the power behind it 1.11 instead of 0.72 (iteration 2 of the change against the medians before). The first half sum came 1.40 us behind the exponentials instead of 1.26.
- PE's granted clock fell to 0.50 in the transition behind 2 us in which PE was busy for 0.95, with waits of 0.82 and 0.44 us for ScalarE's copies, and 10 fillers held it at 1.00 (experiment 4).
